# Row sums of the softmax exponentials: sixteen ScalarE accumulators or one VectorE reduction per tile

## The chip, the cores and the metric

One core of a Trainium2 chip runs the whole program. The metric is device time in microseconds for one execution, the median over several runs. The engines are TensorE (PE, matmuls; PEld, weight loads), VectorE (DVE), ScalarE (ACT), GpSimd (POOL) and SyncE (SP, which here only issues DMAs).

## What is computed

The reference is a transformer layer on x of shape (8, 1024, 256): an attention over the heads of one token, a layernorm, a feed-forward block for the better-scored half of each sequence's tokens, and a second layernorm. What the change touches is the softmax. With 16 heads of width 16, each token has a 16x16 matrix of logits, and the softmax runs along its rows:

```python
att = jnp.einsum('bthd,btgd->bthg', q, k) / jnp.sqrt(jnp.float32(Dh))
att = jax.nn.softmax(att, axis=-1)
out = jnp.einsum('bthg,btgd->bthd', att, v)
```

Afterwards `out` is projected, added to x and normalised; `scores` picks 512 of the 1,024 tokens of a sequence (top-k), these pass through a gelu feed-forward block of width 1,024, and the result is added back to them.

## The kernel before, in words

The 8,192 tokens are cut into 64 tiles of 128, one token to a partition, 8 tiles to a sequence (a batch of the routing). All five engines run the same loop over iterations i, each with its own lag behind the tile that enters: in iteration i TensorE projects tile i (L315 to L342), GpSimd multiplies queries by keys for tile i-1 (L730, elementwise, 128x4096), VectorE reduces these products to logits for tile i-2 (L832) and takes the negated row maximum (L835), ScalarE makes the exponentials of that tile (L512), VectorE normalises tile i-3 (L840, L843) and multiplies it with the values in two halves (L852), TensorE sums these products by transposing matmuls into psO (`sum_values`, L420), and later iterations project (`attention_out`, L355), add the residual (L577), sum squares (L586), form the variance (L909 on VectorE, then L681 on GpSimd), score and rank the tokens.

The order on each engine is written out by hand and held by semaphores. What matters here:

- ScalarE, `exponents` (L506): for each of 16 heads one ACTIVATE with function exp on 16 elements, with the negated maximum as bias and `accum_out` for the row's sum. It waits for the maximum of its tile and, since `expo` has two buffers, for the normalisation of the tile two before. From iteration 4 on, eight heads run before the residual copy, the value copy and the square, and eight after (L602 to L610). In some iterations a gelu (`activate_hidden`, L493) stands ahead of the exponentials, and switching function loads a table.
- VectorE's loop (L826): logits and maximum for tile i-2; then for tile i-3, after `exp_ready`, the reciprocal of the row sums into PSUM, the normalisation, and the two value products; then routed rows (L864), a share of the heads of the next query-key product (L872, L876), score comparisons (L900, L902) and the variance (L909).
- GpSimd's iteration begins with L681, which waits for the variance of VectorE's previous iteration, then the scatters (L703) or the stores of finished rows (L738), and its product L730, which VectorE's next logits reduction reads.
- A planner (`plan`, L46) fixes in which iterations the routed half of a sequence is scattered, loaded, fed forward and stored.

The row sums lie in `row_sum`, two buffers of 16. The change touches lines 156, 512 to 513 and 837 to 841.

Of the kernel before, what the change touches and what calls it, by code (L numbers as in the profile page):

```python
# [8 lines left out]
ALU = mybir.AluOpType  # L9
ACT = mybir.ActivationFunctionType  # L10
AX = mybir.AxisListType

P = 128
# [3 lines left out]
def build_layer(nc, xT, Wq, Wdown, bdown, Wup, Wout, biases, w_router, W1, b1, W2, out,  # L17
                chosen_dram):
    N, D = out.shape
    H, DH = 16, D // 16  # L20
# [90 lines left out]
    with ExitStack() as ctx:  # L111
        def sb(name, shape, dt=F32):
            return ctx.enter_context(nc.sbuf_tensor(name, shape, dt))
# [4 lines left out]
        def sem(name):  # L118
            return ctx.enter_context(nc.semaphore(name))
# [33 lines left out]
        logits = sb("logits", [P, 2, H * H])  # L153
        neg_max = sb("neg_max", [P, 2, H])
        expo = sb("expo", [P, 2, H * H])
        row_sum = sb("row_sum", [P, 2, H])
        pv_prod = sb("pv_prod", [P, H * H * DH])
        oT_sb = sb("oT_sb", [P, KD, P])
        row_sb = sb("row_sb", [P, YR, R])
# [42 lines left out]
        row_inv = psD[:, 384:400]  # L202
# [6 lines left out]
        def q_share(i):  # L209
# [22 lines left out]
        max_ready, exp_ready, inv_ready, probs_ready = (sem("max_ready"), sem("exp_ready"), sem("inv_ready"),  # L232
                                                        sem("probs_ready"))
# [17 lines left out]
        def wait(eng, s, value):  # L251
            if value > 0:
                eng.wait_ge(s, value)

        def tile(i, lag):
            return i - lag if 0 <= i - lag < NT else None
# [220 lines left out]
        def _(act):  # L477
# [28 lines left out]
            def exponents(T, h0, h1):  # L506
                u = T % 2
                if h0 == 0:
                    act.wait_ge(max_ready, T + 1)
                    wait(act, probs_ready, T - 1)  # L510
                for h in range(h0, h1):
                    e = nc.scalar.activation(expo[:, u, h * H:(h + 1) * H], logits[:, u, h * H:(h + 1) * H],  # L512
                                             ACT.Exp, bias=neg_max[:, u, h:h + 1], accum_out=row_sum[:, u, h:h + 1])
                if h1 == H:
                    e.then_inc(exp_ready, 1)

# [72 lines left out]
            for i in range(LASTS):  # L589
# [3 lines left out]
                if i < NT:  # L593
                    copy_projections(i)
                    copy_chosen(i)
                    dense_rows(i)
                    chosen_rows(i)
                    if row_early(i):
                        copy_row(i)
                    if hidden_early(i):  # L600
                        activate_hidden(i)
                    if halfway:  # L602
                        exponents(T, 0, halfway)
                    copy_residual(i)
                    if not row_early(i):
                        copy_row(i)
                    copy_values(i)
                    square_rows(i)
                    if T is not None:
                        exponents(T, halfway, H)  # L610
                else:
                    copy_residual(i)
                    copy_row(i)
                    square_rows(i)
                    if T is not None:
                        copy_chosen(i)
                        exponents(T, 0, H)
                    dense_rows(i)
                    chosen_rows(i)
                    if T is None:  # L620
                        copy_chosen(i)
                if i == 2:
# [9 lines left out]
                    for a in range(KD):  # L632
                        nc.scalar.activation(wout_sb[:, a, 0:D], wout_sb[:, a, 0:D], ACT.Identity,
                                             bias=neg_w_mean[:, a:a + 1]).then_inc(wout_centred, 1)
                if 4 <= i < 4 + FT:

                    f = i - 4
                    g = KD + f
# [103 lines left out]
        def _(dve):  # L742
# [7 lines left out]
            def prepare_rest():  # L750
# [15 lines left out]
                for n in range(TB):  # L766
# [45 lines left out]
                                     accum_out=bias_sb[:, BW + D:BW + D + 1]).then_inc(bias_step, 1)  # L812
# [13 lines left out]
            for i in range(LASTS):  # L826
                R_, V, A, Z = tile(i, 2), tile(i, 3), tile(i, 4), tile(i, 1)
# [9 lines left out]
                if V is not None:  # L837
                    dve.wait_ge(exp_ready, V + 1)
                    wait(dve, probs_ready, V)
                    dve.reciprocal(row_inv, row_sum[:, V % 2, :]).then_inc(inv_ready, 1)  # L840
                    dve.wait_ge(inv_ready, V + 1)
                    wait(dve, pv_ready, 2 * V)
                    dve.tensor_tensor(probs.rearrange("p (h g) -> p h g", h=H),  # L843
                                      expo[:, V % 2, :].rearrange("p (h g) -> p h g", h=H),
                                      row_inv.unsqueeze(2).broadcast_to([P, H, H]), ALU.mult).then_inc(probs_ready, 1)
                    dve.wait_ge(probs_ready, V + 1)
                    weight = probs.rearrange("p (h g) -> p g h", h=H)
                    value = kv_sb[:, V % VR, :].rearrange("p (g e) -> p g e", g=H)[:, :, DH:2 * DH]
                    for c in range(2):
                        g0, g1 = c * HALF, (c + 1) * HALF  # L850
                        wait(dve, oT_half if c == 0 else oT_made, V)
                        dve.tensor_tensor(  # L852
                            pv_prod[:, g0 * D:g1 * D].rearrange("p (g h d) -> p g h d", g=HALF, h=H),
                            weight[:, g0:g1, :].unsqueeze(3).broadcast_to([P, HALF, H, DH]),
                            value[:, g0:g1, :].unsqueeze(2).broadcast_to([P, HALF, H, DH]), ALU.mult
                        ).then_inc(pv_ready, 1)
# [32 lines left out]
                if T is not None:  # L889
# [4 lines left out]
                    if n == 0:  # L894
# [9 lines left out]
                                             accum_out=ties[:, b % 2, n:n + 1]).then_inc(compared, 1)  # L904
# [46 lines left out]
```

## Time and profile before

| | |
|---|---|
| median of 3 runs | 860.24 us (859.98 to 861.82) |
| the profiled execution | 860.96 us, of which the span from first to last instruction is 859.2 us |
| mean granted TensorE clock | 0.961 of full speed |
| instructions | 14,805 |
| DMA | 33.43 MB, 39 GB/s on average |

In the rows further down, a busy time is the sum over an engine's instructions; "idle before" is how long the engine stood still just ahead of an instruction, with what ended it. "issue" as the releaser means that the profile shows nothing that the engine waited for. A start and a duration in us stand ahead of each row of a timeline.

### The profile page before, as it was taken

What the parts mean: (1) busy time and instruction counts of PE and PEld (TensorE: products, weight loads), DVE (VectorE), ACT (ScalarE), POOL (GpSimd) and SP (SyncE); (2) the same over time, 40 slices, a digit from 0 to 9 for tenths busy, and PEclk for the clock granted to TensorE, in tenths of its full rate; (3) what the DMA queues carried; (4) which work ended last, traced back from release to release, by engine and by line L of the source; (5) the groups of instructions that cost most, each with busy time, mean ns of one, the idle gap of its engine ahead of it and who ended that gap; (6) DMA issues with size and microseconds to landing.
All of it is one profiled execution on the core that took longest, in us unless ns stands there. A gap on an engine that the chain in (4) does not pass through costs nothing.

```text
span 859.2 us, 14805 instructions
## 1 busy us (share of the span) xinstructions
PE 752.2 (88%) x4363; PEld 587.6 (68%) x4363; DVE 754.1 (88%) x863; ACT 619.7 (72%) x2907; POOL 694.3 (81%) x361
## 2 busy tenths in 40 slices
PE   7777877688999999989999899989999899998983
PEld 4566776577667776777677776777677776775652
DVE  8999999899899999899999999999999999894000
ACT  2788776666887699768887688868887788775331
POOL 3678887988688899989989899989989998944513
PEclk9899889887999999999999999999999999999997
DMA  5000000110001111111011101110101111011100
GB/s 174 14 23 28 25 14 26 38 62 14 26 32 38 44 38 38 38 51 44 26 37 38 58 26 40 35 63 32 38 28 35 57 38 34 18 38 50 63 13 24
DMA packets 30328, 33.43 MB, mean 39 GB/s; under 512 B 4850, under 2 KB 27488, under 8 KB 30248
## 3 DMA queue, kind: packets, MB, share of 16 engines
q1 hardware_dynamic: 24874, 23.22, 8.3%
q0 software_dynamic: 4608, 8.48, 2.8%
q10 hardware_dynamic: 766, 0.79, 0.3%
q8 instruction: 35, 0.57, 0.2%
q14 instruction: 45, 0.37, 0.1%
HBM read 15.61 MB, written 21.10 MB: 43 GB/s over the span
## 4 chain that ended last, share of the span: by engine, by line
PE 24%; POOL 18%; DVE 18%; issue 11%; ACT 10%; POOLq 0%; DVEq 0%; ACTq 0%
POOL qk_prod L730 12%; DVE logits L832 10%; PE psF L397 10%; PE psO L420 6%; DVE pv_prod L852 5%; ACT expo L512 4%; POOL chosen_dram L703 2%; PE psQ L335 2%; ACT L512 2%; PE psF L410 2%; ACT hidT L493 1%; POOL out L738 1%; POOL row_sb L681 1%; PE psW L355 1%; DVE psD L843 1%
## 5 line engine op out<-in xcount | busy, mean ns | idle before, releaser
L730 POOL TENSOR_TENSOR qk_prod<-q_sb,kv_sb 128x4096 f32<-128x4096 f32 (+4 forms) x64 | 507.3, 7926 | 20.2 <-ACT kv_sb L539 20.1
L420 PE MATMUL psO<-ident,pv_prod 128*128 128x128 f32 x2048 | 266.9, 290 | 65.4 <-DVE pv_prod L852 65.1
L512 ACT ACTIVATE expo<-logits,neg_max 128x16 f32<-128x16 f32 x1024 | 299.3, 297 | 26.1 <-DVE neg_max L835 25.8
L420 PEld LDWEIGHTS psO<-ident,pv_prod 128*128 128x128 f32 x2048 | 245.5, 150 | 92.3 <-issue 75.6
L852 DVE TENSOR_TENSOR pv_prod<-psD,kv_sb 128x2048 f32<-128x2048 f32 x128 | 287.3, 2285 | 2.2
L832 DVE TENSOR_REDUCE logits<-qk_prod 128x256 f32<-128x4096 f32 x64 | 282.5, 4414 | 7.0 <-issue 6.3
L512 ACT ACTIVATION_READ_ACCUMULATOR expo<-logits,neg_max 128x1 f32 x1024 | 195.2, 191 | 0.0
L397 PE MATMUL psF<-chosenT,w_sb 128*128 128x512 f32 x256 | 116.5, 598 | 2.6 <-ACT hidT L493 1.5
L410 PE MATMUL psF<-w_sb,hidT 128*128 128x256 f32 x512 | 115.4, 379 | 0.0
L410 PEld LDWEIGHTS psF<-w_sb,hidT 128*128 128x128 f32 x512 | 94.8, 190 | 14.8
L681 POOL TENSOR_TENSOR row_sb<-var,minus_half 128x2 f32<-128x2 f32 x64 | 46.2, 722 | 54.4 <-DVE var L909 54.0
L703 POOL DMA_INDIRECT chosen_dram<-row_sb,route x64 | 65.0, 1016 | 25.9 <-issue 11.1
L397 PEld LDWEIGHTS psF<-chosenT,w_sb 128*128 128x128 f32 x256 | 47.0, 189 | 50.4 <-issue 47.3
L342 PE MATMUL psKV<-wup_sb,latT_sb 65*128 65x512 f32 x128 | 69.2, 622 | 3.8 <-ACT latT_sb L528 3.8
L355 PE MATMUL psW<-wout_sb,oT_sb 128*128 128x257 f32 x256 | 67.1, 384 | 6.1 <-ACT oT_sb L522 6.1
L335 PE MATMUL psQ<-wq_sb,xT_sb 128*128 128x258 f32 x256 | 70.4, 399 | 0.2 <-DVE wq_sb L803 0.2
L503 ACT ACTIVATE score_row<-psQ 128x128 f32<-128x128 f32 x64 | 17.2, 269 | 65.0 <-PE psQ L365 64.8
L900 DVE TENSOR_SCALAR_CACHE_REDUCE beats<-score_row,row_sb 128x128 bf16<-128x128 f32 (+3 forms) x64 | 51.4, 804 | 10.0 <-ACT score_row L503 10.0
L738 POOL DMA_INDIRECT out<-plus_sb,target x32 | 33.9, 1060 | 25.0 <-ACT plus_sb L566 21.2
L355 PEld LDWEIGHTS psW<-wout_sb,oT_sb 128*128 128x128 f32 x256 | 43.7, 191 | 11.6 <-ACT oT_sb L522 8.2
L493 ACT ACTIVATE hidT<-psF,b_sb 128x512 f32<-128x512 f32 x64 | 41.0, 684 | 14.5 <-PE psF L397 14.3
L319 PE MATMUL psKV<-xT_sb,wdown_sb 128*128 128x128 f32 x256 | 41.9, 288 | 10.2 <-ACT kv_sb L539 5.9
(116 smaller groups left out, 814.5 us busy)
## 6 DMA issues: line engine op xcount, KB each, us to landing
xT_sb<-xT SPq DMA_DIRECT2D x64, 128.0 KB, 2.0
out<-out_sb SPq DMA_DIRECT2D x64, 128.0 KB, 2.0
chosen_x<-chosen_dram SPq DMA_DIRECT2D x32, 130.0 KB, 2.5
w_sb<-W SPq DMA_DIRECT2D x2, 1024.0 KB, 6.3
chosen_dram<-row_sb,route POOLq DMA_INDIRECT x64, 2.3
out<-plus_sb,target POOLq DMA_INDIRECT x32, 2.5
wq_sb<-Wq ACTq DMA_DIRECT2D x1, 257.0 KB, 3.2
wout_sb<-Wout ACTq DMA_DIRECT2D x1, 256.0 KB, 4.8
```

What stands on the lines that cost most here:

```text
L335: mm = pe.matmul(psQ[:, 0:QE], xT_sb[:, T % XR, a, :], wq_sb[:, a, :], start=False, stop=(a == KD - 1))
L342: pe.matmul(psKV[:], latT_sb[:], wup_sb[:], start=True, stop=True).then_inc(kv_made, 1)
L355: mm = pe.matmul(psW[:, 0:E], oT_sb[:, a, :], wout_sb[:, a, :], start=False, stop=(a == KD - 1))
L397: mm = pe.matmul(psF[f % 2][:], w1_sb[:, a, f * P:(f + 1) * P], chosenT[:, a, :], start=(a == 0), stop=(a == KD - 1))
L410: mm = pe.matmul(psF[s % 2][:, 0:D], hidT[:, f, s * P:(s + 1) * P], w2_sb[:, f, :], start=False, stop=(f == FT - 1))
L420: mm = pe.matmul(psO[:, a * P:(a + 1) * P], pv_prod[:, g * D + a * P:g * D + (a + 1) * P], ident[:], start=(g == 0 and a == 0), stop=(g == ...
L512: e = nc.scalar.activation(expo[:, u, h * H:(h + 1) * H], logits[:, u, h * H:(h + 1) * H], ACT.Exp, bias=neg_max[:, u, h:h + 1], accum_out ...
L681: pool.tensor_tensor(row[:, YSCALE:YSCALE + 2], var1[:, T % 2, :], minus_half[:, 0:2], ALU.pow).then_inc(rstd_ready, 1)
L703: pool.indirect_dma_start(chosen_dram[b % 2], bass.IndirectOffsetOnAxis(route[:, b % 2, n:n + 1], 0), row_sb[:, T % YR, :], None, bounds_c ...
L730: pool.tensor_tensor(products(T, 0, hp), heads(q_sb[:, T % QR, 0:hp * DH], 0, hp), keys(T, 0, hp), ALU.mult).then_inc(qk_pool, 1)
L832: dve.tensor_reduce(logits[:, R_ % 2, :], qk_prod[:, R_ % 2, :].rearrange("p (n d) -> p n d", d=DH), AX.X, ALU.add).then_inc(logits_ready, 1)
L852: dve.tensor_tensor(pv_prod[:, g0 * D:g1 * D].rearrange("p (g h d) -> p g h d", g=HALF, h=H), weight[:, g0:g1, :].unsqueeze(3).broadcast_t ...
```

## The change

The exponentials lose their `accum_out`. VectorE makes the 16 row sums of a tile with one reduction over `expo`, between the maximum of the next tile and the reciprocal. The reduction and the reciprocal are ordered by the semaphore `inv_ready`, which now counts two per tile. `row_sum` has one buffer instead of two.

```diff
-        row_sum = sb("row_sum", [P, 2, H])
+        row_sum = sb("row_sum", [P, H])
...
                     e = nc.scalar.activation(expo[:, u, h * H:(h + 1) * H], logits[:, u, h * H:(h + 1) * H],
-                                             ACT.Exp, bias=neg_max[:, u, h:h + 1], accum_out=row_sum[:, u, h:h + 1])
+                                             ACT.Exp, bias=neg_max[:, u, h:h + 1])
...
                     dve.wait_ge(exp_ready, V + 1)
                     wait(dve, probs_ready, V)
-                    dve.reciprocal(row_inv, row_sum[:, V % 2, :]).then_inc(inv_ready, 1)
-                    dve.wait_ge(inv_ready, V + 1)
+                    dve.tensor_reduce(row_sum[:], expo[:, V % 2, :].rearrange("p (h g) -> p h g", h=H), AX.X, ALU.add
+                                      ).then_inc(inv_ready, 1)
+                    dve.wait_ge(inv_ready, 2 * V + 1)
+                    dve.reciprocal(row_inv, row_sum[:]).then_inc(inv_ready, 1)
+                    dve.wait_ge(inv_ready, 2 * V + 2)
                     wait(dve, pv_ready, 2 * V)
```

## Rows read from the trace of the kernel before

**Rows 1.** The page's busy time, share of the span and instructions by engine.

```profile
PE 752.2 (88%) x4363; PEld 587.6 (68%) x4363; DVE 754.1 (88%) x863; ACT 619.7 (72%) x2907; POOL 694.3 (81%) x361
```

**Rows 2.** Stretches: length, busy (instructions) of PE, PEld, DVE, ACT, POOL; PEclk, DMA, GB/s.

```profile
400.00:500.00 100.00, 93.86 (x583) 74.41 (x583) 96.67 (x110) 79.96 (x374) 91.05 (x47) 1.00 0.12 39
...
780.00:860.00 80.00, 59.97 (x247) 38.88 (x244) 7.98 (x25) 25.65 (x60) 30.29 (x46) 0.92 0.11 39
```

**Rows 3.** VectorE's waits: total us, times, the longest.

```profile
DVE var L909 <- ACT square_junk L586: 11.5, 12, 2.8
...
DVE logits L832 <- issue: 6.3, 11, 1.3
```

**Rows 4.** Timeline: two GpSimd products, and the logits reduction behind the first.

```profile
464.67 8.33 POOL L730 TENSOR_TENSOR qk_prod<-q_sb,kv_sb 128x3840 f32<-128x3840 f32 x1
...
473.09 4.42 DVE L832 TENSOR_REDUCE logits<-qk_prod 128x256 f32<-128x4096 f32 x1 [0.38 <-issue]
...
476.88 7.33 POOL L730 TENSOR_TENSOR qk_prod<-q_sb,kv_sb 128x3840 f32<-128x3840 f32 x1
```

**Rows 5.** Timeline of VectorE: one iteration, and the logits reduction eight tiles on.

```profile
448.57 0.22 DVE L909 SCALAR_TENSOR_TENSOR var<-var_factor,squares,psD 128x2 f32<-128x2 f32 x1 [1.23 <-ACT square_junk L586]
448.70 4.41 DVE L832 TENSOR_REDUCE logits<-qk_prod 128x256 f32<-128x4096 f32 x1
453.14 0.42 DVE L835 TENSOR_REDUCE neg_max<-logits 128x16 f32<-128x256 f32 x1
453.48 0.25 DVE L840 RECIPROCAL psD<-row_sum 128x16 f32<-128x16 f32 x1
453.77 0.43 DVE L843 TENSOR_TENSOR psD<-expo,psD 128x256 f32<-128x256 f32 x1
454.23 4.49 DVE L852 TENSOR_TENSOR pv_prod<-psD,kv_sb 128x2048 f32<-128x2048 f32 x2
...
544.22 4.41 DVE L832 TENSOR_REDUCE logits<-qk_prod 128x256 f32<-128x4096 f32 x1
```

**Rows 6.** Timeline of ScalarE: one head's pair, the next head, later operations.

```profile
407.79 0.29 ACT L512 ACTIVATE expo<-logits,neg_max 128x16 f32<-128x16 f32 x1
407.99 0.19 ACT L512 ACTIVATION_READ_ACCUMULATOR expo<-logits,neg_max 128x1 f32 x1
408.08 0.29 ACT L512 ACTIVATE expo<-logits,neg_max 128x16 f32<-128x16 f32 x1
...
408.67 0.46 ACT L577 ACTIVATE row_sb<-psW,q_sb 128x257 f32<-128x257 f32 x1
409.03 0.26 ACT L503 ACTIVATE score_row<-psQ 128x128 f32<-128x128 f32 x1
409.18 0.58 ACT L539 ACTIVATE kv_sb<-psKV 128x512 f32<-128x512 f32 x1
```

**Rows 7.** VectorE's groups by line: a sum of 256 elements (busy us, mean ns).

```profile
L793 DVE TENSOR_REDUCE router_mean<-router_sb 128x1 f32<-128x256 f32 x1 | 0.4, 399 | 0.0
```

**Rows 8.** Timeline of VectorE: the larger holes, and a small one.

```profile
159.49 4.42 DVE L832 TENSOR_REDUCE logits<-qk_prod 128x256 f32<-128x4096 f32 x1 [1.30 <-issue]
...
196.18 4.42 DVE L832 TENSOR_REDUCE logits<-qk_prod 128x256 f32<-128x4096 f32 x1 [1.01 <-issue]
...
233.41 0.22 DVE L909 SCALAR_TENSOR_TENSOR var<-var_factor,squares,psD 128x2 f32<-128x2 f32 x1 [2.78 <-ACT square_junk L586]
...
424.93 0.22 DVE L909 SCALAR_TENSOR_TENSOR var<-var_factor,squares,psD 128x2 f32<-128x2 f32 x1 [0.32 <-ACT square_junk L586]
```

**Rows 9.** The chain that ended last: start us, us, what.

```profile
204.15 6.18 PE psO L420 x32
...
445.95 1.35 ACT expo L512 x9
```

**Rows 10.** Timeline of the tail: hidden matmuls and their first activation.

```profile
773.66 1.88 PE L397 MATMUL psF<-chosenT,w_sb 128*128 128x512 f32 x4
...
775.63 1.26 ACT L493 ACTIVATE hidT<-psF,b_sb 128x512 f32<-128x512 f32 x2
```

## The prediction

> **What bounds the kernel now.** I read the busy totals first, then busy time by stretch, then VectorE's waits, then the instructions and the chain around them. The totals [rows 1] rank TensorE and VectorE equal at 88% and ScalarE at 72%, which settles nothing; the stretches do. In a stretch of 100 us in the middle VectorE is busy for 96.67 us, TensorE for 93.86, GpSimd for 91.05 and ScalarE for 79.96, while the last 80 us hold only 8 us of VectorE [rows 2]. So up to the last 80 us VectorE runs nearly without a break, and the tail behind it belongs to others.
>
> The reader is to see next how little VectorE stands still: in the whole run it waits 11.5 us (12 times, 2.8 at most) for ScalarE's sum of squares at L586, and 6.3 us (11 times) in front of the logits reduction, where the profile names no releaser [rows 3]. I put these 11 down to GpSimd: the product at 464.67 lasts 8.33 us, to 473.00, and the logits reduction that reads it starts at 473.09 after idling 0.38 [rows 4]. Everything else between two logits reductions is back-to-back VectorE work: from 448.70 on it is one logits reduction, the row maximum, the reciprocal, the multiplication by it, the two big products [rows 5], and small work after them. VectorE is the bound, with some 18 us of holes left that others make.
>
> **The change, part by part.**
>
> *ScalarE loses 64 x 16 = 1,024 accumulator reads.* One lasts 0.19 us, but neighbours overlap. One head's pair goes: ACTIVATE at 407.79, read at 407.99, next ACTIVATE at 408.08 [rows 6]. The read takes 0.09 us of the 0.29 us step. Without it I take 0.20 us a head, the present distance from an ACTIVATE to what follows it. The bounds: 0.29 (the next ACTIVATE can start no earlier, nothing gained) and 0.15, which a wider copy without a bias operand takes to the next start (409.03 to 409.18) [rows 6]; 0.20 is of the same instruction, hence nearest. That is 0.09 x 16 = 1.4 us less a tile and 0.09 x 8 = 0.7 us less for the half of the heads that runs ahead of the square in an ordinary iteration. On ScalarE's own account this is worth nothing, since it is not the bound; it counts only where VectorE waits for it.
>
> *VectorE gains one reduction a tile*, 128x256 to 128x16, fp32, SBUF to SBUF. The row maximum has the same shape and takes 0.42 us [rows 5]; a sum of 256 elements into one takes 0.399 [rows 7]. I take 0.42. Its follower, the reciprocal, now depends on it through a semaphore. What such a pair costs shows between reciprocal and multiplication: 453.48 + 0.25 = 453.73, and the next starts at 453.77 [rows 5]; I round the gap to 0.03. So 0.45 us a tile, and 64 x 0.45 = 28.8 us.
>
> An independent follower starts earlier: maximum to reciprocal is 0.34 us from start to start, though the maximum lasts 0.42 [rows 5]. That is the low end of the price, 64 x 0.34 = 21.8 us; it would need the wait to cost nothing. The Trainium skill, "VectorE: DVE Perf Modes", section "The TRN2 errata", tables SBUF-to-SBUF work at 58 cycles plus one per element at 0.96 GHz, by my estimate 0.33 us here, and adds that single operations measure longer. By that table alone the reductions would come to some 21 us and the whole change to about +6 us; the trace has 0.42 for this shape, which decides.
>
> *The added wait.* Behind the reduction and the reciprocal stand, in VectorE's order, the multiplication, both big products, the routed rows, the heads shared with GpSimd, the score comparison and the variance. All shift by 0.45 us a tile, and with them TensorE's sums (through the products) and GpSimd's next product (through the variance). The extra semaphore count costs nothing beyond the gap. The maximum that starts ScalarE's exponentials stays ahead of the reduction. The exponentials that the reduction reads were made an iteration earlier; VectorE hardly ever waits for them now (no such wait in [rows 5]), and a shorter ScalarE makes them earlier. One buffer of sums instead of two is covered by VectorE's own order. No DMA, no queue of SP or GpSimd and no matmul is added or moved.
>
> *What of the 28.8 us falls into holes.* A hole closes where VectorE becomes later than its releaser.
> - In front of the logits reduction: GpSimd's iteration starts from a variance one VectorE iteration earlier, so VectorE is later by one reduction, 0.45, against it. Two of the 11 holes are clearly larger, 1.30 and 1.01 us [rows 8]; they leave 0.85 + 0.56 = 1.4. The others I count as closed (the rest of one or two is a tenth). 6.3 - 1.4 = 4.9 us.
> - In front of the variance: the chain runs from the end of a big product through TensorE's sums and hidden matmuls, ScalarE's table load and eight exponentials, to the square [rows 9]. VectorE's own way there holds one reduction, and the eight exponentials give 0.73, so up to 1.18 us of a hole goes. Five holes are like the one of 0.32 us [rows 8], six like the one of 1.23 [rows 5] (one of them smaller), and one is 2.78, at 233.41 [rows 8]. Its chain goes back to 204.15 [rows 9], two VectorE iterations, so 0.90 + 0.73 = 1.6 goes and 1.1 stays. 11.5 - 1.1 = 10.4 us.
>
> Together 15.3 us, and 28.8 - 15.3 = **+13.5 us**.
>
> *The tail.* ScalarE's last exponentials end 1.4 us sooner, but its first hidden activation after them starts at 775.63, just behind the matmuls that feed it (773.66 + 1.88 = 775.54) [rows 10]. TensorE releases it, so I count 0; the bound is -1.4.
>
> The profiled execution took 860.96 us, a span of 859.2 and 1.8 around it. Forecast for such an execution: 859.2 + 13.5 + 1.8 = 874.5. It lies 0.7 us above the median of the runs, 860.24, so on their footing the forecast is **873.7 us**, +1.6%.
>
> **The rivals.**
>
> *All of it lands (slower still).* The holes are themselves ends of chains that start at VectorE, so each could move with it. Then 28.8 us stand in full: 889.0. For it: product and variance are both VectorE's. Against it: VectorE's own way between them grows by the same reduction, which is what closes a hole. The Trainium skill, "Perfetto Trace Analysis", section "Optimizing Scalar/DVE Operations", says that with VectorE saturated, offloading work to ScalarE may make sense, the reverse of this change. The trace has VectorE at 96.67 of 100 us [rows 2].
>
> *ScalarE gets no faster.* If an ACTIVATE without its sum still takes 0.29 us to the next, the holes before the variance close by one reduction at most: 7 x 0.45 + 5 x 0.32 = 4.75 instead of 10.4, so +19.1: 879.4. For it: plain 128x257 ACTIVATEs last no less (0.46 us) than the 0.29 us of the exponentials [rows 6]. Against it: that one lets its follower start after 0.36 us though it moves 16 times the elements [rows 6].
>
> *GpSimd's product slows beside the new reduction.* The same product of 3,840 elements takes 7.33 or 8.33 us [rows 4], for a reason that I can't read. If one more in each sequence's eight tiles became long where GpSimd is level with VectorE, as at 473, that is 8 x 1.0 = +8: 881.7. Against it: long and short ones both overlap a logits reduction [rows 4, 5], ten times the new work. The Trainium skill, "SBUF — State Buffer", section "Who interferes with whom", has a VectorE reduction never contend with GpSimd on trn2; that lowers this case's chance from about 0.10 to 0.06, and no row above speaks against it.
>
> *ScalarE is the bound after all (faster).* The place is the variance's wait. If the shorter ScalarE frees the 11.5 us and the reduction hides in the latency between maximum and reciprocal, the time falls. All holes and the tail give at most 11.5 + 6.3 + 1.4 = 19.2, so the reduction must cost under 19.2 / 64 = 0.30 us. At 0.25 us: 16.0 - 19.2 = -3.2, 857.0. Nothing of this shape costs less than 0.34 from start to start [rows 5].
>
> *The change doesn't do what it says*, and the reads stay though unused: ScalarE as in the second rival, 879.4; its chance is in that one.
>
> **How the numbers follow.** Forecast 0.70 (of it 0.10 near the low price); ScalarE no faster 0.11; all of it 0.06; GpSimd slower 0.06; faster 0.04; holes and reduction cancel 0.03. A measurement of this kernel can tell about 0.2% (1.7 us) from no change. So faster 0.04, same 0.03, slower 0.93. The range starts at the low price, 21.8 - 15.3 = +6.5: 866.7, and a little below for the tail's 1.4: 866. It ends at GpSimd's case, 882, and takes in ScalarE's. Outside lie the full 28.8 and the cases of no loss, 0.13.
>
> **What the next profile would show.** Right: the read's group at the exponentials is gone, and the ACTIVATEs step by about 0.20; 64 new reductions of about 420 ns, reciprocal 0.45 behind each; VectorE's busy time up by 27 to about 781 us; the variance's wait down from 11.5 to near 1 us, the one before the logits from 6.3 to about 1.5; eight tiles in the middle, now 95.5 us (448.70 to 544.22 [rows 5]), take 95.5 + 8 x 0.45 - (1.18 + 0.32 + 0.38) = 97.2. Wrong: holes as large as before with a longer period (all of it lands); a step of 0.29 (ScalarE no faster); more long products (GpSimd); a reciprocal less than 0.3 us behind the reduction's start (faster).

## The result and the profile after

The changed kernel takes 874.6 us in the median of 4 runs, against 860.11 for the kernel before; the ratio is 1.016, 95% interval 1.0138 to 1.0183, some +13.8 us. One of the four runs, 1257.17 us at a mean granted TensorE clock of 0.568, is left out of the ratio; the other three took 873.61, 873.75 and 875.45. The profiled execution took 873.61 us, its span 871.8 (859.2 before).

The page's busy time by engine, which answers to [rows 1]:

```profile
PE 755.7 (87%) x4363; PEld 589.4 (68%) x4363; DVE 780.1 (89%) x927; ACT 531.5 (61%) x1883; POOL 694.2 (80%) x361
```

ScalarE lost 1,024 instructions and 88 us of busy time, VectorE gained 64 instructions and 26.0 us. ScalarE's 88 us are not in the time; VectorE's 26 are, in part.

The stretch 400 to 500 us, which answers to the first of [rows 2], and VectorE's waits, which answer to [rows 3] (total us, times, longest):

```profile
400.00:500.00 100.00, 93.25 (x558) 73.25 (x557) 97.62 (x117) 67.15 (x240) 89.38 (x44) 0.98 0.12 38
```

```profile
DVE beats L903 <- ACT score_row L503: 8.7, 2, 5.8
...
DVE logits L832 <- POOL qk_prod L730: 1.9, 4, 0.5
DVE logits L832 <- issue: 1.6, 4, 0.9
...
DVE var L912 <- ACT square_junk L586: 0.3, 1, 0.3
```

The wait for the square is nearly gone, 0.3 us instead of 11.5. The waits in front of the logits reduction are 3.5 us; before they were 6.9, the 6.3 of [rows 3] and two short ones named for the product. So 11.2 + 3.4 = 14.6 us of these holes closed.

The first line is a hole that [rows 3] do not hold. Behind its last logits reduction VectorE waits for ScalarE's copies of the scores, and two of the 64 reductions fall there. Before, these waits were 1.3 us longer:

```profile
DVE beats L900 <- ACT score_row L503: 10.0, 3, 6.5
```

The price, in one iteration of VectorE's timeline (start us, us):

```profile
455.15 0.22 DVE L912 SCALAR_TENSOR_TENSOR var<-var_factor,squares,psD 128x2 f32<-128x2 f32 x1
455.90 4.42 DVE L832 TENSOR_REDUCE logits<-qk_prod 128x256 f32<-128x4096 f32 x1 [0.53 <-POOL qk_prod L730]
460.35 0.42 DVE L835 TENSOR_REDUCE neg_max<-logits 128x16 f32<-128x256 f32 x1
460.69 0.41 DVE L840 TENSOR_REDUCE row_sum<-expo 128x16 f32<-128x256 f32 x1
461.13 0.26 DVE L843 RECIPROCAL psD<-row_sum 128x16 f32<-128x16 f32 x1
461.43 0.43 DVE L846 TENSOR_TENSOR psD<-expo,psD 128x256 f32<-128x256 f32 x1
461.89 4.49 DVE L855 TENSOR_TENSOR pv_prod<-psD,kv_sb 128x2048 f32<-128x2048 f32 x2
...
552.97 4.41 DVE L832 TENSOR_REDUCE logits<-qk_prod 128x256 f32<-128x4096 f32 x1
```

Compare with [rows 5]. From the maximum's start to the next start it is 0.34 us as before; the reduction follows, and the reciprocal stands 461.13 - 460.69 = 0.44 us behind the reduction's start. 64 x 0.44 = 28.2 us. These are the same tiles as in [rows 5]: eight of them take 552.97 - 455.90 = 97.07 us, against 95.52.

The first lines also show what became of the hole of 1.23 us that stood in front of the variance in this iteration. It is closed, but the logits reduction right behind now waits 0.53 us for GpSimd, where it waited for nothing.

The sum: 28.2 - 14.6 - 1.3 = 12.3 us. The profiled spans differ by 12.6, and VectorE's waits for the routed rows' matmuls are 0.3 us longer (31.1 against 30.8 at L867).

ScalarE's timeline, a group of eight heads and what follows (compare [rows 6]):

```profile
428.04 1.70 ACT L512 ACTIVATE expo<-logits,neg_max 128x16 f32<-128x16 f32 x8
429.64 0.46 ACT L577 ACTIVATE row_sb<-psW,q_sb 128x257 f32<-128x257 f32 x1
```

Eight heads take 429.64 - 428.04 = 1.60 us from start to next start, 0.20 each, where it was 0.29. The Trainium skill, "ScalarE: Activation LUTs", section "What ACT_TABLE_LOAD costs", puts an ACTIVATE with a bias operand at about 280 ns plus 0.833 per element and lets neighbours overlap by 93; for 16 elements that is, as an estimate, 0.20 us. The trace agrees.

GpSimd's product, by form, tells of the case in which it slows:

```profile
L730 POOL TENSOR_TENSOR qk_prod<-q_sb,kv_sb 128x3840 f32<-128x3840 f32 x19 | 150.1, 7901 | 0.2
```

In the same view of before the mean of these 19 was 7,912 ns. Nothing slowed.

### The profile page after: what moved, and what is told of

It reads as the page before. It is cut to its first block, busy times and chain, and to the rows that moved or that the text cites. A ratio compares the mean times of both kernels' runs of the same rounds, so it can differ in the third digit from the quotient of the medians.

```text
span 871.8 us, 13845 instructions
## 1 busy us (share of the span) xinstructions
PE 755.7 (87%) x4363; PEld 589.4 (68%) x4363; DVE 780.1 (89%) x927; ACT 531.5 (61%) x1883; POOL 694.2 (80%) x361
## 4 chain that ended last, share of the span: by engine, by line
POOL 37%; DVE 21%; issue 12%; PE 8%; ACT 3%; POOLq 1%; DVEq 0%; ACTq 0%
POOL qk_prod L730 28%; DVE logits L832 9%; DVE pv_prod L855 5%; PE psF L397 4%; POOL chosen_dram L703 3%; POOL row_sb L681 3%; DVE beats L903 2%; POOL out L738 2%; PE psO L420 2%; PE psF L410 1%; DVE rank_junk L905 1%; POOL row_sb L684 1%; DVE psD L846 1%; DVE row_sum L840 1%; POOL rstd L722 1%
## 5 line engine op out<-in xcount | busy, mean ns | idle before, releaser
L730 POOL TENSOR_TENSOR qk_prod<-q_sb,kv_sb 128x4096 f32<-128x4096 f32 (+4 forms) x64 | 507.0, 7921 | 17.7 <-ACT kv_sb L539 17.4
L420 PE MATMUL psO<-ident,pv_prod 128*128 128x128 f32 x2048 | 272.5, 293 | 84.0 <-DVE pv_prod L855 83.7
L420 PEld LDWEIGHTS psO<-ident,pv_prod 128*128 128x128 f32 x2048 | 248.0, 152 | 115.9 <-issue 94.6
L512 ACT ACTIVATE expo<-logits,neg_max 128x16 f32<-128x16 f32 x1024 | 216.0, 298 | 26.9 <-DVE neg_max L835 26.8
L522 ACT ACTIVATE oT_sb<-psO 128x256 f32<-128x256 f32 x64 | 24.4, 381 | 107.3 <-PE psO L420 107.3
L335 PEld LDWEIGHTS psQ<-wq_sb,xT_sb 128*128 128x128 f32 x256 | 45.8, 200 | 6.8 <-issue 1.3
L534 ACT ACTIVATE q_sb<-psQ 128x258 f32<-128x258 f32 x64 | 24.6, 384 | 41.0 <-PE psQ L335 37.9
```

The lines of the kernel that those rows point to most:

```text
L335: mm = pe.matmul(psQ[:, 0:QE], xT_sb[:, T % XR, a, :], wq_sb[:, a, :], start=False, stop=(a == KD - 1))
L420: mm = pe.matmul(psO[:, a * P:(a + 1) * P], pv_prod[:, g * D + a * P:g * D + (a + 1) * P], ident[:], start=(g == 0 and a == 0), stop=(g == ...
L730: pool.tensor_tensor(products(T, 0, hp), heads(q_sb[:, T % QR, 0:hp * DH], 0, hp), keys(T, 0, hp), ALU.mult).then_inc(qk_pool, 1)
```

## The experiments

**VectorE's part alone.** The reads stay, into a buffer that nobody reads.

```diff
+        sum_junk = sb("sum_junk", [P, 2, H])
...
-                                             ACT.Exp, bias=neg_max[:, u, h:h + 1])
+                                             ACT.Exp, bias=neg_max[:, u, h:h + 1], accum_out=sum_junk[:, u, h:h + 1])
```

> The changed kernel with the sixteen accumulator reads kept on ScalarE (their sums go to a buffer that nobody reads), so VectorE's part of the change alone. My theory: VectorE pays 0.44 us a tile for the reduction, and some of it falls into its waits for the sum of squares (L586), which ScalarE's relief closes for the other part. Without the relief those waits close by one reduction only (two at the long one): of 11.5 us some 6.3 stay (5 x 0.78 + 0.5 + 1.9), against 0.3 in the changed kernel, so 874 + 6 = 880 us, range 877 to 882; the reads' step back at 0.29 us. Rival (ScalarE's relief is worth nothing, the reduction alone closes the waits): 874 us. Rival (nothing of the 28 us was covered by waits but through the relief): 885 us or more.

Measured: 878.05 us, ratio to the kernel before 1.0203 (1.0186 to 1.022). Its waits:

```profile
DVE var L913 <- ACT square_junk L587: 6.7, 7, 2.3
...
DVE logits L833 <- issue: 1.6, 3, 0.9
```

The five waits of 0.32 us before the variance closed and seven stayed, each smaller by what VectorE had become later: five are 0.77 or 0.78 now, 1.23 less 0.45. That is the theory's arithmetic, 6.7 us against 6.3; the 0.4 too much is in the long wait, 2.3 us against 1.9. The time is 2 us below 880, since the waits before the logits came out smaller (2.1 us against the changed kernel's 3.5). The reduction costs +17.3 us by itself; the rival by which ScalarE's relief is worth nothing (874) falls, as does the one of 885.

**ScalarE's part alone.** No accumulators and no reduction; the reciprocal reads a constant, so the kernel leaves out the row sums of the softmax.

```diff
+            dve.memset(row_sum[:], 4.0)
...
-                    dve.tensor_reduce(row_sum[:], expo[:, V % 2, :].rearrange("p (h g) -> p h g", h=H), AX.X, ALU.add
-                                      ).then_inc(inv_ready, 1)
-                    dve.wait_ge(inv_ready, 2 * V + 1)
                     dve.reciprocal(row_inv, row_sum[:]).then_inc(inv_ready, 1)
-                    dve.wait_ge(inv_ready, 2 * V + 2)
+                    dve.wait_ge(inv_ready, V + 1)
```

> ScalarE's part of the change alone: no accumulators and no reduction; the reciprocal reads a constant, so the softmax is left without its row sums. My theory: ScalarE is not the bound, so its 1.4 us a tile shows only in VectorE's waits for the square, which lose 0.73 each (7 x 0.73 + 5 x 0.32 = 6.7 us): 860.1 - 6.7 = 853.4 us, range 851 to 857, VectorE busy 754 us as before. Rival (the relief is worth nothing): 860. Rival (ScalarE bound the kernel and only the reduction hid it): 845 us or less.

Measured: 856.05 us, ratio 0.9946 (0.993 to 0.9963): -4.7 us. VectorE's waits, and the place of the 1.23 us hole:

```profile
DVE logits L833 <- issue: 5.5, 11, 1.4
DVE logits L833 <- POOL qk_prod L730: 4.7, 7, 1.0
DVE var L910 <- ACT square_junk L586: 3.8, 7, 1.2
```

```profile
445.12 0.22 DVE L910 SCALAR_TENSOR_TENSOR var<-var_factor,squares,psD 128x2 f32<-128x2 f32 x1 [0.49 <-ACT square_junk L586]
445.95 4.42 DVE L833 TENSOR_REDUCE logits<-qk_prod 128x256 f32<-128x4096 f32 x1 [0.61 <-POOL qk_prod L730]
```

ScalarE's relief does take 0.73 us from each long wait: 1.23 became 0.49, and the total fell by 7.7 us. But behind it stands GpSimd, whose product is needed 0.8 us later: 0.61 us of the 0.73 come back at once, and the waits before the logits grow from 6.9 to 10.2. 7.7 - 3.3 = 4.4 us is what is left of 88 us that ScalarE no longer works. The forecast, 6.7 us less, left out what GpSimd takes back.

**The reduction twice.**

```diff
+                    for c in range(2):
-                    dve.tensor_reduce(row_sum[:], expo[:, V % 2, :].rearrange("p (h g) -> p h g", h=H), AX.X, ALU.add
-                                      ).then_inc(inv_ready, 1)
-                    dve.wait_ge(inv_ready, 2 * V + 1)
+                        dve.tensor_reduce(row_sum[:], expo[:, V % 2, :].rearrange("p (h g) -> p h g", h=H), AX.X, ALU.add
+                                          ).then_inc(inv_ready, 1)
+                        dve.wait_ge(inv_ready, 3 * V + 1 + c)
                     dve.reciprocal(row_inv, row_sum[:]).then_inc(inv_ready, 1)
-                    dve.wait_ge(inv_ready, 2 * V + 2)
+                    dve.wait_ge(inv_ready, 3 * V + 3)
```

> The changed kernel with the reduction made twice per tile, one after the other with a wait between. My theory: the first reduction used up nearly all of VectorE's holes, so the second lands almost in full: 64 x 0.44 = 28.2 us less some 2 to 3 us of the 3.5 left in front of the logits: 874.3 + 25.5 = 900 us, range 897 to 903. Rival (each reduction costs half because the other half is always covered): 888 us.

Measured: 899.1 us, ratio 1.0449 (1.0431 to 1.0466). Its span is 897.2, 25.4 above the changed kernel's 871.8, where the change itself, ScalarE's relief included, had brought 12.6. The waits before the logits are down to 1.3 us and the one before the variance is gone. The first reduction met 18 us of holes; the second met under 4, and is paid nearly in full.

**The sum ahead of the maximum.** The changed kernel, with only the order of VectorE's small operations changed.

```diff
+                if V is not None:
+                    dve.wait_ge(exp_ready, V + 1)
+                    wait(dve, probs_ready, V)
+                    dve.tensor_reduce(row_sum[:], expo[:, V % 2, :].rearrange("p (h g) -> p h g", h=H), AX.X, ALU.add
+                                      ).then_inc(inv_ready, 1)
+                if R_ is not None:
                     dve.wait_ge(logits_ready, R_ + 1)
                     dve.tensor_reduce(neg_max[:, R_ % 2, :], logits[:, R_ % 2, :].rearrange("p (h g) -> p h g", h=H),
                                       AX.X, ALU.max, negate=True).then_inc(max_ready, 1)
                 if V is not None:
-                    dve.wait_ge(exp_ready, V + 1)
-                    wait(dve, probs_ready, V)
-                    dve.tensor_reduce(row_sum[:], expo[:, V % 2, :].rearrange("p (h g) -> p h g", h=H), AX.X, ALU.add
-                                      ).then_inc(inv_ready, 1)
                     dve.wait_ge(inv_ready, 2 * V + 1)
```

> The changed kernel with the reduction placed between the logits reduction and the row maximum, so that neither the maximum (waits for the logits) nor the reciprocal (waits for the sums) stands right behind what it depends on. Theory: of the 0.44 us a tile some 0.2 us is the wait of a dependent instruction for its forerunner, at two places (0.03 of gap and 0.08 of overlap lost each), so VectorE's own time falls by 0.21 x 64 = 13.4 us; the waits that the full price had closed come back for some 3 to 4 us: 864 us, range 861 to 868. The reduction's start to the next start drops from 0.44 to 0.34 us. Rival (the price is the reduction's own 0.41 us in any order): 873 to 875 us. Rival (the maximum comes 0.3 us later and ScalarE's exponentials with it, so that VectorE waits for the square again): over 868 us.

Measured: 863.11 us, ratio 1.0023 (1.0012 to 1.0034). VectorE's timeline:

```profile
58.89 4.41 DVE L832 TENSOR_REDUCE logits<-qk_prod 128x256 f32<-128x4096 f32 x1
63.22 0.41 DVE L837 TENSOR_REDUCE row_sum<-expo 128x16 f32<-128x256 f32 x1
63.55 0.41 DVE L841 TENSOR_REDUCE neg_max<-logits 128x16 f32<-128x256 f32 x1
63.87 0.25 DVE L845 RECIPROCAL psD<-row_sum 128x16 f32<-128x16 f32 x1
64.16 0.43 DVE L848 TENSOR_TENSOR psD<-expo,psD 128x256 f32<-128x256 f32 x1
```

The sum starts at 63.22, before the logits reduction ends (58.89 + 4.41 = 63.30), the maximum 0.33 us behind the sum, the reciprocal 0.32 behind the maximum. From the logits' start to the multiplication it is 5.27 us here, 461.43 - 455.90 = 5.53 in the changed kernel and 453.77 - 448.70 = 5.07 before [rows 5]. So the same reduction costs 0.20 us a tile instead of 0.46 over this stretch, and the change as a whole 2 us instead of 14. Of the 0.26 x 64 = 16.6 us some 5 come back as waits: 6.6 us before the logits and 2.1 before the variance, where it was 3.5 and 0.3. Five of the six before the variance are 0.29 us, which is 1.23 less 0.20 and 0.73: what the cheaper reduction leaves open, with nothing added by a later maximum, so that rival falls.

**The same order without the reduction.** The kernel before, with the reciprocal moved ahead of the maximum.

```diff
+                if V is not None:
+                    dve.wait_ge(exp_ready, V + 1)
+                    wait(dve, probs_ready, V)
+                    dve.reciprocal(row_inv, row_sum[:, V % 2, :]).then_inc(inv_ready, 1)
+                if R_ is not None:
                     dve.wait_ge(logits_ready, R_ + 1)
...
                 if V is not None:
-                    dve.wait_ge(exp_ready, V + 1)
-                    wait(dve, probs_ready, V)
-                    dve.reciprocal(row_inv, row_sum[:, V % 2, :]).then_inc(inv_ready, 1)
                     dve.wait_ge(inv_ready, V + 1)
```

> The kernel before (accumulators on ScalarE, no reduction) with only the order of VectorE's small operations changed: the reciprocal of the older tile between the logits reduction and the row maximum. Theory from the run with the sum ahead of the maximum: a dependent instruction right behind its forerunner costs about 0.11 us more than an independent one, and this order takes away two such places, 0.22 x 64 = 14 us of VectorE's time. Where GpSimd or ScalarE releases VectorE (23 of the 64 iterations) the waits grow by the same amount, so 0.22 x 41 = 9 us stay: 851.5 us, range 848 to 855. The reciprocal starts 0.08 us before the end of the logits reduction and the multiplication follows the maximum by 0.34. Rival (the order gives nothing without the reduction): 860. Rival (GpSimd takes over as the bound and gives all of it back): 857 or more.

Measured: 853.94 us, ratio 0.9919 (0.9906 to 0.9933): 0.8% less than the kernel before. VectorE's timeline:

```profile
442.28 4.41 DVE L832 TENSOR_REDUCE logits<-qk_prod 128x256 f32<-128x4096 f32 x1
446.61 0.25 DVE L837 RECIPROCAL psD<-row_sum 128x16 f32<-128x16 f32 x1
446.77 0.38 DVE L840 TENSOR_REDUCE neg_max<-logits 128x16 f32<-128x256 f32 x1
447.06 0.42 DVE L845 TENSOR_TENSOR psD<-expo,psD 128x256 f32<-128x256 f32 x1
```

From the logits' start to the multiplication it is 4.78 us instead of 5.07, so 0.29 us a tile, 18.6 us, go out of VectorE's way; 14 were forecast. The multiplication follows the maximum by 0.29 us where 0.34 was expected, and the maximum lasts 0.38 us instead of 0.42; why is not shown. Only 6.8 us arrive. The rest went mostly into waits, 16.6 us where it was 11.5, and 10.8 before the logits where it was 6.9:

```profile
DVE var L911 <- ACT square_junk L586: 16.6, 12, 2.2
...
DVE logits L832 <- issue: 10.1, 13, 1.6
```

**The changed kernel again**, on one chip with the run above, unchanged.

> The changed kernel once more, beside the others on one chip: 874 us, ratio 1.015 to 1.017 to the kernel before, if the two first differences (span 12.6 us, median 14.5 us) are of the same thing.

Measured: 874.86 us, ratio 1.0162 (1.0148 to 1.0176). The profiled span is 873.0, 13.8 above the kernel before. VectorE's waits:

```profile
DVE beats L903 <- ACT score_row L503: 8.7, 2, 5.8
DVE logits L832 <- POOL qk_prod L730: 2.2, 4, 0.7
...
DVE logits L832 <- issue: 1.7, 4, 0.9
...
DVE var L912 <- ACT square_junk L586: 1.3, 1, 1.3
```

Here 10.2 + 3.0 + 1.3 = 14.5 us of holes closed, and 28.2 - 14.5 = 13.7. The two profiles of the changed kernel differ by 1.2 us, and 1.0 of it is one hole, the one that was 2.78 us before [rows 8]: 0.3 us of it are left in the first and 1.3 here. TensorE's 32 sums near the head of its chain, 6.18 us before [rows 9], tell why; the first profile, then this one:

```profile
209.24 5.35 PE psO L420 x32
```

```profile
209.68 6.38 PE psO L420 x32
```

The mean granted clock over these sums was 0.58 before, 0.68 in the first profile and 0.57 here, so TensorE spent part of them at the lower of its two levels (1.2 and 2.4 GHz). In the 6.15 us ahead of them it had been busy for 2.31, 3.79 and 2.67 us.

**The change only where VectorE waits for ScalarE**, with the reciprocal ahead of the maximum elsewhere.

```diff
+    def summed_later(T):
+        return hidden_early(T + 2)
...
+                    if summed_later(T) and h < HALF:
+                        e = nc.scalar.activation(expo[:, u, h * H:(h + 1) * H], logits[:, u, h * H:(h + 1) * H],
+                                                 ACT.Exp, bias=neg_max[:, u, h:h + 1])
...
+                    if summed_later(V):
+                        dve.tensor_reduce(row_sum[:, V % 2, 0:HALF],
+                                          expo[:, V % 2, 0:HALF * H].rearrange("p (h g) -> p h g", h=HALF), AX.X, ALU.add
+                                          ).then_inc(inv_ready, 1)
```

> The reciprocal ahead of the maximum, as in the run before, and the change only where VectorE waits for ScalarE: in the 16 tiles whose exponentials follow a gelu ahead of the square, heads 0 to 7 lose their accumulators and one 128x128 reduction makes their sums, between the logits reduction and the maximum. Theory: the relief takes 0.73 us from each of 12 waits for the square (8.8 us, of 16.6), GpSimd gives back some 3 to 4 us of that as in the run without sums, and 16 reductions cost about 0.22 us each, 3.5 us, partly in the waits: 1 to 3 us less than 853.9, so 852 us, range 850 to 855. Rival (GpSimd gives all of the relief back): 856 us or more. Rival (nothing is given back): 848 us.

Measured: 853.42 us, ratio 0.9914 (0.9901 to 0.9928), no different from 0.9919. The wait for the square fell from 16.6 to 6.5 us, but the waits before the logits grew from 10.8 to 13.1, VectorE waited 2.1 us for exponentials instead of 0.6, and its busy time rose by 6.1: -10.1 + 2.3 + 1.5 + 6.1 comes to nothing. My 1 to 3 us were not there. The reductions cost 0.38 us of busy time each, not 0.22; in these tiles the reciprocal moves back behind the maximum, which I had not counted.

## Why the prediction was right, and which step missed

**VectorE is the bound; the price.** Right. The reduction lasts 0.41 us and its follower starts 0.44 us behind its start; 0.45 was forecast, 0.6 us more over 64 tiles. That it counts nearly in full once the holes are closed is shown by doubling it.

**ScalarE's step without the read.** Right: 0.20 us. That this is worth little although ScalarE loses 88 us of work is shown by giving the relief without the reduction: 4.7 us. Beside the reduction it is worth 878.05 - 874.86 = 3.2 us. The rival "ScalarE gets no faster" was in effect run as VectorE's part alone: 878.05, forecast 879.4.

**What falls into holes.** Forecast were 10.4 us at the square and 4.9 before the logits, 15.3 together. In the two profiles 11.2 and 10.2 closed at the square, 3.4 and 3.0 before the logits. The step that missed is "The others I count as closed": I looked only at the holes that were there. At three of the holes of about 1.23 us before the variance that closed, GpSimd's product was just behind and opened new ones of about 0.5 us, at 260.97, 455.90 (shown above) and 650.77, 1.5 us together. I followed the added work through each chain, but did not ask at a closed hole what is late next.

At the long hole the step was right, and the 0.3 us of the first profile, against 1.1 forecast, was the luck of one execution. Counting TensorE's sums there at the length that they had, the rule (2.78 less two reductions less 0.73) gives 1.15 - 0.83 = 0.32 in the first profile and 1.15 + 0.20 = 1.35 in the second, against 0.29 and 1.34 in the trace. With the reads kept the sums took 6.59 us: 2.78 - 0.90 + 0.41 = 2.29, and the trace has 2.28.

Two smaller misses ran the other way: the waits for the scores (1.3 us), where two of the 64 reductions fall that the prediction charged in full, and the price. They nearly cancel the 1.5 to 1.9 us before the logits. So that 13.5 lies so close to the measured 13.8 is in part luck.

**The tail.** From the last logits reduction to the end it is 97.5 us, 97.7 before, with two reductions in it. Next to nothing of ScalarE's 1.4 us arrives at the end, as counted.

**The low end of the price.** It was named as "it would need the wait to cost nothing", 0.34 us from start to start. The run with the sum ahead of the maximum reaches it (0.33) with the wait in place, because another instruction stands between. So the low end was real, but a matter of order, which the change doesn't touch.

**GpSimd slowing, everything landing, ScalarE as the bound.** None of them showed: the product's mean is the same to 0.2%, 14.6 us of holes closed, and ScalarE's relief alone brings less than 5 us.

## What to carry to other kernels

Moving work off an engine that isn't the bound pays only in the bound engine's waits for it; list these waits and cap the gain by them, and then ask at each one who is late next, since here a second engine took back 3 of 8 us. Price an added instruction by the distance from its start to the next start, not by its duration, and look at whether the next one depends on it. On a saturated engine the order of small instructions can be worth as much as one of them: put an independent one between a producer and its consumer. And before reading a difference of 1 us between two profiles as an effect of the change, look at a second profile of the same kernel: another engine's granted clock can move a hole by as much.

## What the runs showed of the hardware that I had not expected

Among these small operations an independent VectorE instruction started about 0.08 us before its forerunner ended, a dependent one about 0.03 us after, so a place in the order was worth 0.11 us here. In the kernel before, reordering three operations of each tile took 13.9 us off VectorE's busy time and 6.8 us off the kernel's. The Trainium skill, "VectorE: DVE Perf Modes", section "The DRAIN you can't avoid", says that the next operation does not start until the pipe is empty and that a semaphore between operations cost nothing extra in its measurement, though one that isn't held starts earlier. Here the pair joined by a semaphore took 0.44 us from start to start and the independent one 0.33 for the same reduction, and that decides for such small operations.

GpSimd's product of 3,840 elements takes either 7.3 or 8.3 us [rows 4], and the traces show what goes with it: the slot of `q_sb`, the ring of seven buffers that it reads the queries from (L730). In all nine profiles, without an exception, the products of 4,096, 3,840 and 3,584 elements are some 1.0 us longer in slots 0, 2, 4 and 6 (the tile's number modulo 7) than those of the same size in slots 1, 3 and 5. The two of [rows 4] are tiles 39 and 40, in slots 4 and 5. So the two lengths go with a buffer, and not with what VectorE does beside them. Why a slot matters is not shown: a slot is 258 numbers of 4 bytes, so neighbouring slots differ by 8 bytes in where they start within 16, but no run moved the ring.
